# A recurrence, two products and an int8 layer: the bias goes into the state on ScalarE, Wc is split in other pieces, and the last pair is reordered

## What was changed

The scanned state is turned into h in place, on ScalarE (`to_h`, scale 1 - lam and a bias column), before its split; Wc is used unscaled. `bias_row`, its operands and the additions to bcr are gone. Wc is laid out by the host in four pieces, the first of which has a place of its own; VectorE makes all low halves of Wc, GpSimd none. The carry is copied after each group of the scan. The columns' scales csr are copied by ScalarE. `mm3(0)` stands a chunk later; the last chunk's products stand ahead of `mm3(NT - 4)`. In SyncE's queue `turn_q(2c)` stands ahead of the store of tile 2c - 1. The last two tiles' x is loaded into XT.

```diff
-    wcTd = nc.dram_tensor("wcT", [D, D], F32, kind="ExternalInput")
+    wcTd = nc.dram_tensor("wcT", [4, 128, 2 * D], F32, kind="ExternalInput")
...
+        SC = [gb[:], ST[1], ST[2], ST[3]]
...
-        WP = [2, 4, 0, 5, 1, 3, 6]
+        WP = [0, 4, 1, 5, 2, 3, 6]
...
                 def load_wc(n):
-                    if n < 2:
-                        e.wait_ge(v_wl, n + 1)
-                    else:
+                    if n == 1:
+                        e.wait_ge(v_wl, 2)
+                    elif n >= 2:
                         e.wait_ge(g_wl, n - 1)
-                    e.dma_start(ST[n].rearrange("p (k f) -> p k f", k=2),
-                                bass.AP(wcTd, n * 128 * D, [[D, 128], [512 * D, 2], [1, D]])).then_inc(ld_wc[n], 16)
...
-                for c in range(NCH):
-                    if c:
+                for c in range(NCH - 1):
+                    if c > 1:
                         store_y(2 * c - 2)
-                    if c + 1 < NCH:
-                        load_x(2 * c + 2)
+                    load_x(2 * c + 2)
                     if c == 0:
                         turn_r(5)
                     if c + 3 < NCH:
                         load_xT(2 * c + 6)
+                    if c == 1:
+                        store_y(0)
                     if c == 0:
                         turn_r(6)
                     if c + 3 < NCH:
                         load_xT(2 * c + 7)
                     if c == 0:
                         turn_r(7)
-                    if 0 < c < NCH - 1:
+                    turn_q(2 * c)
+                    if c:
                         store_y(2 * c - 1)
-                    turn_q(2 * c)
-                    if c + 1 < NCH:
-                        load_x(2 * c + 3)
+                    load_x(2 * c + 3)
                     turn_q(2 * c + 1)
+                turn_q(NT - 2)
+                store_y(NT - 4)
+                turn_q(NT - 1)
...
-                def wc_lo_raw(n):
-                    e.wait_ge(a_ch, 3 * n + 1)
-                    e.tensor_tensor(wcombs(wsl, 0, 2, n), ST[n][:, D:2 * D].rearrange("p (m f) -> p m f", m=2),
-                                    wcombs(wsh, 0, 2, n), OP.subtract).then_inc(g_cl, 1)
-                def wc_lo_sum(n):
-                    e.wait_ge(a_ch, 3 * n + 3)
-                    e.tensor_tensor(wcombs(wsl, 3, 5, n), WT[n % 2][:, 0:1024].rearrange("p (m f) -> p m f", m=2),
-                                    wcombs(wsh, 3, 5, n), OP.subtract).then_inc(g_cl, 1)
...
+                            if c == 0 and t < 2:
+                                e.wait_ge((a_ch, v_cl)[t], 2 * kk + (1 if r % 2 == 0 and r < 6 else 2))
...
-                bias_row()
-                for c in range(NCH):
-                    if c + 1 < NCH:
-                        mm1(c + 1, 3)
+                for c in range(NCH - 1):
+                    mm1(c + 1, 3)
+                    if c == 1:
+                        mm3(0, 0)
+                        mm3(0, 1)
                     for r in range(5):
                         prod(c, r)
-                    if 0 < c < NCH - 1:
+                    if c:
                         mm3(2 * c - 1, 0)
                         mm3(2 * c - 1, 1)
                     prod(c, 5)
...
                         if c == 0:
                             scale_row()
                         mm1(c + 2, 2)
-                    if c == NCH - 1:
-                        mm3(2 * c - 1, 0)
-                        mm3(2 * c - 1, 1)
-                    mm3(2 * c, 0, ps3 if c < NCH - 1 else ps1)
-                    mm3(2 * c, 1, ps3 if c < NCH - 1 else ps1)
+                        if c:
+                            mm3(2 * c, 0)
+                            mm3(2 * c, 1)
+                for r in range(5):
+                    prod(NCH - 1, r)
+                mm3(NT - 4, 0)
+                mm3(NT - 4, 1)
+                prod(NCH - 1, 5)
+                prod(NCH - 1, 6)
+                mm3(NT - 3, 0)
+                mm3(NT - 3, 1)
...
                 def wc_sums(n):
-                    b, t, om = ST[n], WT[n % 2], omc[:, n:n + 1]
-                    e.wait_ge(a_sc, n + 1)
+                    b, t = SC[n], WT[n % 2]
+                    e.wait_ge(ld_wc[n], 16)
                     if n >= 2:
-                        e.wait_ge(a_ch, 3 * n - 3)
-                        e.wait_ge(g_cl, 2 * n - 2)
-                    e.scalar_tensor_tensor(t[:, 0:512], b[:, 512:1024], om, b[:, 1536:2048],
-                                           OP.mult, OP.subtract).then_inc(v_T, 1)
+                        e.wait_ge(a_ch, 2 * n - 2)
+                    e.tensor_tensor(t[:, 512:1024], b[:, 0:512], b[:, 512:1024], OP.subtract).then_inc(v_T, 1)
+                    e.tensor_tensor(t[:, 0:512], b[:, 0:512], b[:, 1536:2048], OP.subtract).then_inc(v_T, 1)
                     e.wait_ge(v_T, 4 * n + 1)
-                    e.scalar_tensor_tensor(t[:, 1024:1536], b[:, 0:512], om, t[:, 0:512],
-                                           OP.mult, OP.subtract).then_inc(v_T, 1)
-                    e.wait_ge(v_T, 4 * n + 2)
-                    e.tensor_tensor(t[:, 512:1024], b[:, 1536:2048], t[:, 1024:1536], OP.subtract).then_inc(v_T, 1)
+                    e.tensor_tensor(t[:, 1024:1536], b[:, 1536:2048], t[:, 512:1024], OP.subtract).then_inc(v_T, 1)
+                    e.wait_ge(v_T, 4 * n + 3)
                     e.tensor_tensor(t[:, 1536:2048], b[:, 1024:1536], t[:, 1024:1536], OP.subtract).then_inc(v_T, 1)
                 def wc_lo(n):
-                    e.wait_ge(a_ch, 3 * n + 2)
-                    e.scalar_tensor_tensor(wcomb(wsl, 2, n), ST[n][:, 0:512], omc[:, n:n + 1], wcomb(wsh, 2, n),
-                                           OP.mult, OP.subtract).then_inc(v_cl, 1)
-                    e.wait_ge(a_ch, 3 * n + 3)
+                    e.wait_ge(a_ch, 2 * n + 1)
+                    e.tensor_tensor(wcombs(wsl, 0, 3, n), SC[n][:, 512:2048].rearrange("p (m f) -> p m f", m=3),
+                                    wcombs(wsh, 0, 3, n), OP.subtract).then_inc(v_cl, 1)
+                    e.wait_ge(a_ch, 2 * n + 2)
                     e.wait_ge(v_T, 4 * n + 4)
-                    e.tensor_tensor(wcombs(wsl, 5, 7, n), WT[n % 2][:, 1024:2048].rearrange("p (m f) -> p m f", m=2),
-                                    wcombs(wsh, 5, 7, n), OP.subtract).then_inc(v_cl, 1)
+                    e.tensor_tensor(wcombs(wsl, 3, 7, n), WT[n % 2].rearrange("p (m f) -> p m f", m=4),
+                                    wcombs(wsh, 3, 7, n), OP.subtract).then_inc(v_cl, 1)
...
-                def carry(c):
-                    e.wait_ge(v_scan, 8 * c + 8)
-                    e.tensor_copy(car[:].unsqueeze(2), G[:, :, CT - 1:CT]).then_inc(v_car, 1)
+                    e.wait_ge(v_scan, 2 * n + 2)
+                    e.tensor_copy(car[:, 2 * g:2 * g + 2].unsqueeze(2),
+                                  G[:, 2 * g:2 * g + 2, CT - 1:CT]).then_inc(v_car, 1)
                 def sum1(c):
-                    e.wait_ge(v_scan, 8 * c + 8)
+                    e.wait_ge(a_h, 8 * c + 8)
...
                 scan(0)
                 scan(1)
+                wc_sums(0)
                 scan(2)
-                wc_sums(0)
+                wc_sums(1)
+                wc_lo(0)
                 scan(3)
-                carry(0)
+                wc_lo(1)
                 sum1(0)
-                wc_lo(0)
                 sum2(0)
-                wc_sums(1)
+                wc_sums(2)
                 sum4(0)
-                wc_lo(1)
+                wc_lo(2)
                 scan(4)
-                wc_sums(2)
+                wc_sums(3)
                 scan(5)
-                wc_lo(2)
-                wc_sums(3)
                 wc_lo(3)
                 rhs_max(0)
                 scan(6)
...
+                evac(NCH - 1, 0)
+                norm1_t(NT - 3)
+                q_round(NT - 4)
+                evac(NCH - 1, 1)
+                norm1_r(NT - 3)
+                evac(NCH - 1, 2)
+                evac(NCH - 1, 3)
+                absmax(NT - 3)
+                evac(NCH - 1, 4)
                 norm1_t(NT - 2)
+                q_round(NT - 3)
                 norm1_r(NT - 2)
+                mm3_evac(NT - 4)
                 evac(NCH - 1, 5)
                 evac(NCH - 1, 6)
                 evac(NCH - 1, 7)
+                absmax(NT - 2)
                 norm1_t(NT - 1)
-                absmax(NT - 2)
+                q_round(NT - 2)
...
+                def wc_hi_raw(n):
                     e.wait_ge(ld_wc[n], 16)
-                    if n == 0:
-                        e.wait_ge(v_om, 1)
-                    e.activation(ST[n][:, D:2 * D], ST[n][:, D:2 * D], AF.Copy,
-                                 scale=omc[:, n + 4:n + 5]).then_inc(a_sc, 1)
-                def wc_hi(n):
-                    e.wait_ge(a_sc, n + 1)
```

(216 more changed lines are left out.)

35 lines of the change are left out of this document (15 added, 20 removed).

## The computation

```python
lam = jax.nn.sigmoid(log_lambda_raw)
x_b = jnp.einsum('btd,ed->bte', x, Wb) + bb
values = (1.0 - lam) * x_b
h_all = _linear_recurrence(lam, values)          # h_t = lam * h_(t-1) + values_t
out = jnp.einsum('btd,ed->bte', h_all, Wc) + bc
z = out + x
z = (z - mu) / jnp.sqrt(var + LN_EPS) * gamma + beta
x = _layernorm(x + z)
# int8 layer: rows of x and columns of rhs are scaled by absmax / 127, rounded, multiplied
acc = lax.dot_general(q_lhs, q_rhs, ...)
x = _layernorm(x + acc * lhs_scale * rhs_scale)
```

## The kernel as it stood

| what | value |
|---|---|
| median of 3 runs (lowest, highest) | 1617.1 us (1616.21, 1617.75) |
| profiled execution | 1615.8 us |
| its span, slowest core | 1613.8 us |
| TensorE busy | 1504.0 us (93%) |
| VectorE busy | 1271.5 us (79%) |
| ScalarE busy | 819.6 us (51%) |
| GpSimd busy | 812.7 us (50%) |
| idle of TensorE in 0 to 200 us | 60.9 us |
| idle of TensorE in 200 to 1520 us | 14.4 us |
| idle of TensorE in 1520 to 1614 us | 34.8 us |

### Its profile

How to read it: one execution, slowest core, us unless ns; L and a number is a source line. 1 busy time by engine, 2 the same in 40 slices (tenths; PEclk the granted TensorE clock), 3 DMA queues, 4 the chain that set the end, 5 groups by cost and what they waited for, 6 DMA issues and landing times.

```text
span 1613.8 us, 30559 instructions; the slowest of 8 cores (1606.4 to 1613.8 us)
## 1 busy us (share of the span) xinstructions
PE 1504.0 (93%) x9912; PEld 971.3 (60%) x9912; DVE 1271.5 (79%) x1974; ACT 819.6 (51%) x1416; POOL 812.7 (50%) x432
## 2 busy tenths in 40 slices
PE   4576999999999999999999999999999999999965
PEld 3434656666666666666656666666666666656622
DVE  6888777788777778877877788787777877777775
ACT  4435445454554545555545554554555545445445
POOL 5553455545554555564545545554545564554540
PEclk9797999999999999999999999999999999999988
DMA  8234132223313223232132332222223222132221
GB/s 279 92 92 113 53 92 59 86 92 79 86 61 91 81 64 92 79 92 85 61 92 62 83 92 80 86 66 86 84 61 93 79 93 85 60 92 53 66 66 53
DMA packets 107516, 135.67 MB, mean 84 GB/s; under 512 B 79712, under 2 KB 79712, under 8 KB 106976
## 3 DMA queue, kind: packets, MB, share of 16 engines
q1 hardware_dynamic: 107072, 133.72, 28.2%
q10 hardware_dynamic: 288, 0.01, 0.0%
HBM read 81.27 MB, written 33.55 MB: 71 GB/s over the span
## 4 chain that ended last, share of the span: by engine, by line
PE 55%; DVE 17%; ACT 11%; issue 8%; DMA 7%; DVEq 1%; SPq 1%; ACTq 0%; POOL 0%; POOLq 0%
PE psb L449 28%; PE psa L395 17%; PE psc L470 9%; DMA qT<-qb 6%; ACT junk L901 3%; DVE pool L604 3%; DVE pool L658 2%; DVE pool L654 2%; DVE pool L628 2%; DVE stats L636 2%; ACT pool L931 2%; ACT junk L926 2%; ACT stats L895 1%; ACT ah L874 1%; DVE pool L601 1%
## 5 line engine op out<-in xcount | busy, mean ns | idle before, releaser
L314 POOL TENSOR_TENSOR al<-gS,ah 128x512 bf16<-128x512 f32 x160 | 219.3, 1371 | 558.8 <-ACT ah L874 558.2
L470 PE MATMUL psc<-qrs,qT 128*128 128x512 bf16 x1008 | 231.4, 383 | 46.1 <-DMA qT<-qb 31.0
L395 PE MATMUL psa<-xh,wbl 128*128 128x256 bf16 x1984 | 236.8, 273 | 0.0
L395 PE MATMUL psa<-xh,wbh 128*128 128x256 bf16 x1984 | 236.8, 273 | 0.0
L395 PE MATMUL psa<-xl,wbh 128*128 128x256 bf16 x1984 | 236.8, 273 | 0.0
L449 PE MATMUL psb<-wsh,ah 128*128 128x512 bf16 x896 | 231.0, 380 | 5.0 <-DVE pool L601 5.0
L329 POOL TENSOR_TENSOR pool<-pool,bcr 128x1024 f32<-128x1024 f32 x64 | 163.8, 2559 | 139.3 <-DMA pool<-x 129.8
L449 PE MATMUL psb<-wsh,al 128*128 128x512 bf16 x896 | 230.8, 380 | 0.0
L449 PE MATMUL psb<-wsl,ah 128*128 128x512 bf16 x896 | 230.8, 380 | 0.0
L395 PEld LDWEIGHTS psa<-xh,wbh 128*128 128x128 bf16 x1984 | 194.1, 98 | 35.5
L395 PEld LDWEIGHTS psa<-xl,wbh 128*128 128x128 bf16 x1984 | 194.2, 98 | 22.4
(11 more groups left out here) (117 smaller groups left out, 1972.1 us busy)
## 6 DMA issues: line engine op xcount, KB each, us to landing
XT<-xT SPq DMA_DIRECT2D x64, 512.0 KB, 4.4
pool<-x SPq DMA_DIRECT2D x64, 512.0 KB, 3.9
y<-pool SPq DMA_DIRECT2D x64, 512.0 KB, 3.1
pool<-wcT SPq DMA_DIRECT2D x4, 1024.0 KB, 10.4
pool<-wbT SPq DMA_DIRECT2D x3, 1024.0 KB, 14.8
pool<-rhsT SPq DMA_DIRECT2D x6, 512.0 KB, 4.1
pool<-wbT SPq DMA_DIRECT2D x2, 512.0 KB, 8.1
csr<-rhsT SPq DMA_DIRECT2D x2, 512.0 KB, 6.3
```

Source lines behind the costliest of these rows:

```text
L314: e.tensor_tensor(piece(al, r), PSRC[r], piece(ah, r), OP.subtract).then_inc(g_pl, 1)
L395: ins = e.matmul(ps1[b][:, jo * CT:(jo + 1) * CT], wt[:, kk * D + j * 128: kk * D + (j + 1) * 128], xt[:, kk * CT:(kk + 1) * CT], start=(i ...
L470: ins = e.matmul(ps[h][:], qT[i % 2][:, kk * 128:(kk + 1) * 128], qrs[:, kk * D + h * 512: kk * D + (h + 1) * 512], start=(kk == 0), stop= ...
```

## Expected

TensorE was taken to bind the kernel outside its two ends; gains of 32 + 11 + 12 = 55 us gave 1562 us, set to 1559 for a granted clock falling less often, range 1544 to 1579.

## On the chip

The edit cost 11.6% of the run time.

The changed kernel took 1806.4 us against 1616.65 us beside it: 189.7 us more, a ratio of 1.116 (95% interval 1.112 to 1.121). It got slower where faster was forecast.

What follows compares the result with a forecast made beforehand.

Steps and rivals of the forecast that it cites:

- the rival: ScalarE, every pair: eight added activations delay the turned q, 74 us added, 1647 us in all; chance of slower 0.03.
- TensorE binds the middle: Between the two ends TensorE sets the time; from 165 to 1520 us its only listed wait is 13.2 us.
- The middle's gain, 11 us: Middle: turning q no longer waits behind a store, so 11 of TensorE's 13.2 us of waiting go.
- The start, 32 us: Start: without the bias row and GpSimd's splits of Wc, about 32 us of the 14 + 18 + 13.9 + 9 go.
- The end, a gain of 12 us: End: the last pair's products fill TensorE's idle 15.3 us, of which 12 us are kept as gain.

## Looking back

### Why the prediction was wrong: two in-order engines that wait for each other in every pair

**The main cause** is the place of two activations in ScalarE's order. The activation that turns a quarter of the state into h waits for a scan that VectorE makes. In each pair one of them stands ahead of ScalarE's part of the second normalization and one ahead of its scaling for q. That work was ready or nearly so, and VectorE needs its results before it goes on to the next scan. So VectorE waits for ScalarE, ScalarE for VectorE, and the two waits add up instead of overlapping: from the first normalization of the second tile to its absmax (the largest magnitude of a row) 8.6 us in place of 4.7, from there to the rounding 6.1 in place of 3.4. A pair of tiles takes 53.5 us and not 46.6, over some 30 pairs 208 us. With these two activations moved behind the scaling for q, and nothing else, the kernel took 1.021 times the time of the kernel before in place of 1.116: 156 of the 190 us. With only the first moved it took 1720.2 us; with all activations in place but 8 columns wide in place of 256, 1757.7 us.

The Trainium skill's page "TensorE: Matmul & The Clock Gate" lists, in the table at its head, strict first-in-first-out queues for ScalarE and VectorE. The trace agrees: in a pair of the changed kernel ScalarE's second normalization started, at 1046.02 us, within the last 0.1 us of the activation ahead of it, though its input had been there for 4.9 us.

**The step that failed** is the answer to the rival. The prediction named the right danger, eight activations a pair on the way to the turned q, and put 74 us on it, then set it aside because there is a whole pair of slack between a scan and the products that use it. That slack concerns the products; it says nothing of the instructions behind the activation on ScalarE, and these were held: VectorE waits 134.2 us for the second normalization and 70.1 us for the scaling. The way of the state was checked, the order of the engine was not. The price was also thought of as work: 8 x 0.3 us. One activation of 128x256 took 0.59 us, but most of the loss was the wait ahead of it, 3.8 to 4.1 us for each of the first two.

**The sign of "TensorE binds the middle"** followed. Before, VectorE waited 142.5 us for TensorE in its two groups of evictions (200 to 1520 us); after, 46 us (200 to 1700 us), and 249 us for ScalarE at the absmax, the rounding and the first sum. With 37.2 us busy in a pair of 46.6, VectorE had under 10 us to spare for its waits, and the new hand-overs took more than that.

**The middle's gain, 11 us from turning q ahead of the store: right.** Alone in the kernel before this gave a ratio of 0.991, with the wait for the turned q down from 13.2 to 1.8 us and the middle 10.6 us shorter by the mean of the eight cores. In the changed kernel TensorE waits for VectorE's evictions in the middle, and this gain can't be seen.

**The start, 32 us: right in direction, sized too large.** The first product of pair 1 came 17.9 us earlier (151.51 for 169.45 us). By the mean of the eight cores it is 15.1 us. The bias row's work and waits on TensorE did go, but VectorE set the pace. Without the row's operands its first scan starts 17.1 us earlier (22.15 for 39.21 us); then it makes all the low halves of Wc, and its first scan of chunk 1 starts only 3.0 us earlier (66.72 for 69.73 us). TensorE, with no bias row to do, waits 15.1 us for that scan. The term put at 32 us measured about half.

**The end, a gain of 12 us: wrong in sign.** From the end of pair 30's products to the end it is 75.9 us in place of 70.0. TensorE's hole of 15.3 us ahead of the last pair's products was filled with them, but the last tile's x, now loaded into another buffer, is issued behind a store that waits for the normalization of an earlier tile; the load (3.98 us), the addition (2.35 us) and the eviction follow, and TensorE waits 11.2 us for them.

**The granted clock** fell as well: 0.92 of full speed between 200 and 800 us on the profiled core and 0.95 on core 0, against 1.00. After a wait of 4.25 us the next two groups of four 128x512 products took 1.8 and 1.9 us in place of 1.03, the time of the lower level of 1.2 GHz against 2.4. It goes with the waits: with the activations moved the clock in that stretch was 1.00 again. It is not the main loss, for a pair takes 53.2 us on a core with 0.94 over the whole run and 53.5 us on one with 0.90. The two cores with 0.90 took 1804 to 1805 us and the others, with 0.94, 1789 to 1795; why these two fell lower is not shown.

**What stays open.** With the activations moved a pair still takes 48.1 us. VectorE is then busy for 40.0 us of it (997.87 of 1200 us, by 48.1), against 37.2 us (958.88 of 1200, by 46.6): four copies of the carry at 0.51 us on average in place of one at 0.17, and the last sum at 2.53 us in place of 1.34. It also waits 1.7 us for the activation of the last quarter of the state, ahead of its first sum, and 2.0 us for the splits. Moving that activation ahead of the last normalization made the kernel 63 us slower again (1.060 times the time of the kernel before); moving an eviction ahead of the sums instead left a pair at 48.0 us. How the rest divides into more work and more hand-overs was not settled; a kernel with one copy of the carry was not tried, nor one with the last x loaded ahead of the store.

### What to carry to other kernels

When work is added to an engine that is half idle, look at what stands behind it in that engine's order, not only at who needs its result: an instruction that waits for a later step of another engine stops everything ready behind it. If the two engines hand work to each other in every round, draw the circle of their orders and add it up; a wait on both sides adds, and a round is as long as that circle as soon as it exceeds the busiest engine's work. Put such an instruction behind the last result that the other engine needs in this round, and look again: one more activation put one place too early cost 63 us here.

### What the runs showed of the hardware

The same VectorE instruction, the last sum of the state (128x512, two float32 inputs from SBUF), took 0.69 us at 59.88 us of the changed kernel, where GpSimd was idle, and 2.53 us in the middle, at 1029.04 us of the kernel with the activations moved behind the scaling for q. There GpSimd had a subtraction from 1028.89 to 1031.02 us, and the sum ended at 1031.57 us, 0.55 us behind it:

```profile
1028.89 2.13 POOL L311 TENSOR_TENSOR xl<-XT,xh 128x1024 bf16<-128x1024 f32 x1
```

```profile
1029.04 2.53 DVE L576 TENSOR_TENSOR gS<-gS,Sb 128x512 f32<-128x512 f32 x1 [2.03 <-POOL al L320]
```

The Trainium skill's "GPSIMD Engine Reference", section "1. Specifications", says that GpSimd shares its SBUF interfaces with VectorE and that VectorE's instructions with two SBUF inputs contend for them; this case agrees, with 1.84 us between the two. No run moved GpSimd's work alone, so the cause is read from these rows. If it holds, the busy time of VectorE contains waiting of its own, which no row of waits shows. One of the four carry copies of a pair (128x2, a single input from SBUF) tells the same: it took 1.52 us at 1011.69 us, and ended with GpSimd's addition at 1013.2 us; the other three took 0.17 us each, as all four do in the middle of the changed kernel.
